# Audio tower on one core: the input in token layout as well, block softmax within a partition, six stages in flight

**Profiler page.** One profiled execution on the slowest core, in us unless ns is written; L12 is line 12 of the kernel. 1 busy time (PEld: TensorE's weight loads), 2 busy tenths in 40 slices (PEclk: granted clock), 3 DMA queues, 4 the chain that ended last, 5 costly groups with the idle time before them and its releaser, 6 DMA issues. The chain is left out here.

```text
span 778.7 us, 11223 instructions
## 1 busy us (share of the span) xinstructions
PE 644.8 (83%) x3080; PEld 368.5 (47%) x3080; DVE 596.5 (77%) x1368; ACT 401.5 (52%) x1000; POOL 380.1 (49%) x546
## 2 busy tenths in 40 slices
PE   0658988898888898898888888988889889889498
PEld 0334454455445445445445544544544544554253
DVE  3476779779778878877977977887887897778552
ACT  2525556465465555645646646555564564642222
POOL 2474635645654653663563564465466356322131
PEclk9988999999999999999999999999999999999789
DMA  8702063023113203303302311320330330100000
GB/s 330 284 36 88 28 229 122 21 102 122 59 63 121 99 22 121 111 10 121 118 21 104 121 64 57 121 102 20 121 111 10 121 92 29 61 7 1 17 0 0
DMA packets 22959, 65.98 MB, mean 85 GB/s; under 512 B 3472, under 2 KB 9952, under 8 KB 22432
## 3 DMA queue, kind: packets, MB, share of 16 engines
q1 hardware_dynamic: 22944, 65.80, 24.6%
HBM read 62.57 MB, written 3.09 MB: 84 GB/s over the span
## 5 line engine op out<-in xcount | busy, mean ns | idle before, releaser
L719 PE MATMUL psum<-mats,aT 128*128 128x512 f32 x288 | 132.4, 610 | 2.7 <-ACT aT L541 0.7
L382 POOL TENSOR_TENSOR products<-xx,wproj 128x1024 f32<-128x1024 f32 x48 | 113.8, 2372 | 11.9 <-DMA xx<-in_x 11.9
L925 DVE CUSTOM_DVE_ANT_0 product<-xx,wproj,wproj_b 128x256 f32<-128x256 f32 x192 | 103.3, 592 | 11.8 <-DMA xx<-in_x 10.9
L934 DVE TENSOR_TENSOR max<-xx 128x2048 f32<-128x2048 f32 x24 | 92.5, 3856 | 0.0
L678 PE MATMUL psum<-xx,spread 128*32 128x512 f32 x768 | 88.6, 602 | 3.8 <-POOL spread L397 3.6
L702 PE MATMUL psum<-mats,stats 128*128 128x256 f32 x288 | 68.5, 387 | 27.4 <-ACT stats L526 26.8
L497 ACT ACTIVATE xx<-xx 128x4096 f32<-128x4096 f32 x24 | 86.6, 3608 | 0.0
L412 POOL TENSOR_TENSOR oT<-qs,aug 128x512 f32<-128x512 f32 x24 | 30.4, 1265 | 114.1 <-DVE qs L1049 114.1
L719 PEld LDWEIGHTS psum<-mats,aT 128*128 128x128 f32 x288 | 53.7, 193 | 63.9 <-issue 58.9
L506 ACT ACTIVATE products<-products 128x256 f32<-128x256 f32 x192 | 76.7, 401 | 12.4 <-POOL products L385 12.4
L368 POOL TENSOR_TENSOR ve<-mv,const 128x1 f32<-128x1 f32 x96 | 18.4, 191 | 125.0 <-DVE mv L990 125.0
(11 more groups left out here) (170 smaller groups left out, 1286.2 us busy)
## 6 DMA issues: line engine op xcount, KB each, us to landing
xx<-in_x SPq DMA_DIRECT2D x92, 512.0 KB, 5.7
mats<-in_mats SPq DMA_DIRECT2D x1, 3596.0 KB, 19.5
pos<-in_L_tok_pos_emb SPq DMA_DIRECT2D x48, 64.0 KB, 2.7
tower_out<-h SPq DMA_DIRECT2D x47, 64.0 KB, 2.0
experts<-in_experts SPq DMA_DIRECT2D x1, 2048.0 KB, 8.4
rows<-in_rows SPq DMA_DIRECT2D x1, 1796.0 KB, 11.7
xx<-in_zeros SPq DMA_DIRECT2D x2, 512.0 KB, 4.3
xx<-in_experts SPq DMA_DIRECT2D x1, 1024.0 KB, 4.8
```

What stands on the lines that cost most here:

```text
L382: pool.tensor_tensor(product[:], xx[p][:, 0, part * JR * D:(part + 1) * JR * D].rearrange("p (j d) -> p j d", j=JR), wproj[:].rearrange("p ...
L719: last = pe.matmul(to, aT[:, c, :], w[:, c, :], start=(c == 0), stop=(c == 1))
L925: last = dve.tensor_tensor_reduce(out=product[:, c % JR, :], in0=xx[p][:, 0, c * D:(c + 1) * D], in1=wproj[:], scale=1.0, scalar=wproj_b[: ...
L934: dve.tensor_tensor(max2[:], rows[:, :, 0:2 * D], rows[:, :, 2 * D:4 * D], ALU.max).then_inc(S["maxed2"], 1)
```

**Starting point.**

| what | value |
|---|---|
| time, median of 3 runs (lowest to highest) | 779.26 us (778.46 to 779.36) |
| the profiled execution's own time | 780.75 us |
| its span | 778.7 us |
| busy: TensorE (PE) | 644.8 us (83%) |
| busy: VectorE (DVE) | 596.5 us (77%) |
| busy: ScalarE (ACT) | 401.5 us (52%) |
| busy: GpSimd (POOL) | 380.1 us (49%) |
| granted TensorE clock, mean | 0.978 |
| DMA | 65.98 MB, mean 85 GB/s |

**Task.**

```python
blocks = x.reshape(B, n_blocks, 16, D)                       # B = 64, n_blocks = 47, D = 256
w = softmax(einsum('bnkd,do->bnko', blocks, w_proj_w)[..., 0] + w_proj_b[0], axis=-1)
wmean = einsum('bnk,bnkd->bnd', w, blocks)
wvar = einsum('bnk,bnkd->bnd', w, (blocks - wmean[:, :, None, :]) ** 2)
stats = concatenate([wmean, sqrt(wvar + 1e-8), blocks.max(axis=2)], axis=-1)
h = layernorm(stats @ s_proj_w + s_proj_b) * ln_g + ln_b + pos_emb
...
q, k, v = (a @ Wq + bq), (a @ Wk + bk), (a @ Wv + bv)        # a = layernorm(h), 8 heads of 64
attn = softmax(sum(q * k, per head) * scale, over heads)
state = decay * state + (1 - decay) * attn * v               # one step for each token
o = (q * state + sigmoid(q * aug)) @ Wo + bo
h = h + layernorm(o) * ln_scale + ln_bias
...
out = h + silu(z @ sw1.T) * (z @ sw3.T) @ sw2.T              # z = layernorm(h)
out[first 8 tokens] += routed experts                        # top 2 of 8, tokens in sorted order
```

**Patch.**

- The input is loaded twice: into `xt` with a whole token (16 rows) on one partition, and into `xx` as before, with its partitions in another order.
- All 16 dot products of a token run on VectorE, from `xt` and a copy of the weights in PSUM. Logit maximum, exponentials and their sum stay within a partition, and so does the block maximum, in four halvings. The TensorE steps and the VectorE steps that crossed partitions go, and GpSimd's products and ScalarE's sums with them.
- ScalarE copies the exponentials into the layout of `xx` by 16 small instructions a tile; the division by their sum is made after the weighted sums.
- The bias matmuls of two projections go: ScalarE writes the bias into PSUM, and the matmuls add to it.
- `hold_clock`, matmuls without use, goes.
- The attention weights are divided within the instruction that multiplies them with the values; one step of the state moves from VectorE to GpSimd.
- Six tiles are in flight after the load (`at(1)` to `at(6)`), and each engine has a new order. `experts` is loaded late, into `xt`; the output store and the loads share one queue in a new order.

```diff
+LAGS = 6
+        xt = [sb(f"xt{i}", P, BLOCK * D) for i in range(2)]
...
 # loads (SyncE)
+            def load_token_rows(tile):
+                t, p, n = tile
+                done(sp, "maxed8", tile, 2)
+                for tl in range(2):
+                    sp.dma_start(xt[p][tl * CLIPS:(tl + 1) * CLIPS, :],
+                                 x[:, bass.ds((2 * t + tl) * BLOCK, BLOCK), :].rearrange("b r d -> b (r d)")).then_inc(xt_in[p], 16)
+            def load_block_rows(tile):
+                done(sp, "summed", tile, 2)
...
-                                 src.rearrange("b (q j) d -> b q (j d)", q=Q)).then_inc(x_in[p], 16)
+                                 src.rearrange("b (q j) d -> q b (j d)", q=Q)).then_inc(xx_in[p], 16)
+            def window_of_loads(at, k):
+                if at(6):
+                    store(at(6), 1 if is_tile(at(6), TILES - 1) else 2)
+                if at(0):
+                    load_last_token_rows(at(0)) if is_tile(at(0), TILES - 1) else load_token_rows(at(0))
+                if at(1):
+                    load_pos(at(1))
+                if at(0):
+                    load_last_block_rows(at(0)) if is_tile(at(0), TILES - 1) else load_block_rows(at(0))
...
 # GpSimd: products() goes
+            def decay_state(tile):
+                done(pool, "stated0", tile)
+                pool.tensor_tensor(decayed[:], state[tile[1]][:, :, 0:CLIPS], decay[:], ALU.mult).then_inc(S["decayedd"], 1)
+            # order: decay_state(5) residual_bias(5) carry_state(4) add_aug(5) spread_weights(2) add_pos(3)
+            #        rstd_of(2, 5) rstd_of(0, 3) rstd_of(3, 5) rstd_of(1, 3)
...
 # ScalarE: sum_products() goes
-                act.activation(expo[:], shifted[:], ACT.Exp).then_inc(S["exped"], 1)
+                act.activation(expo[tile[1]][:], logit[:], ACT.Exp, bias=neg_lmax[:, 0:1], accum_out=expo_sum[:, 0:1]).then_inc(S["exped"], 1)
+            def place_weights(tile):
+                done(act, "exped", tile)
+                done(act, "spreaded", tile, 1)
+                for s in range(ST):
+                    for q in range(Q):
+                        last = act.activation(weight[q * BL:(q + 1) * BL, s * JR:(s + 1) * JR],
+                                              expo[tile[1]][s * BL:(s + 1) * BL, q * JR:(q + 1) * JR], ACT.Copy)
+                last.then_inc(S["spaced"], 1)
+                act.activation(mean_var[:, 0, :], sums[:, 0:D], ACT.Identity, scale=inv_sum[:, 0:1])
+                act.activation(mean_sq[:], sums[:, 0:D], ACT.Square, scale=inv_sum[:, 0:1]).then_inc(S["msqed"], 1)
+            def seed_token(tile):
+                act.activation(token_p[:, 0:D], sproj_b, ACT.Copy).then_inc(S["seeded0"], 1)
+            # order: attention_in(4) augment_tanh(5) gate_and_tanh(6) evacuate_a(4) seed_out(5) evacuate_g(6) evacuate_q(4)
+            #        squares(1) exp_logits(1) exp_scores(4) ffn_in(5) mean_and_square(2) place_weights(1) seed_token(2)
+            #        evacuate_maxima(2) evacuate_z(5) evacuate_stats(2)
...
 # TensorE: logit_max_rows(), block_max_cols(), block_sums(), hold_clock() go
                 for c in range(6):
-                    last = pe.matmul(bank[4][:, 0:D], stats[p][:, c, :], sproj[:, c, :], start=(c == 0), stop=False)
-                last = pe.matmul(bank[4][:, 0:D], ones[0:1, :], sproj_b[0:1, :], start=False, stop=True)
+                    last = pe.matmul(token_p[:, 0:D], stats[p][:, c, :], sproj[:, c, :], start=False, stop=(c == 5), skip_group_check=True)
+            # transpose_maxima: 2 transposes for 8
+            # order: project_stats(3) transpose_a(4) ffn_up3(6) query(4) transpose_g(6) project_out(5) ffn_down(6) key(4)
+            #        weighted_sums(2) value(4) transpose_maxima(2) transpose_z(5) transpose_stats(2) transpose_u(4)
+            #        transpose_q(4) ffn_up1(5)
...
 # VectorE
-                    last = dve.tensor_tensor_reduce(out=product[:, c % JR, :], in0=xx[p][:, 0, c * D:(c + 1) * D], in1=wproj[:],
+                    last = dve.tensor_tensor_reduce(out=product[:, j, :], in0=xt[p][:, c * D:(c + 1) * D], in1=wproj_p[:, 0:D],
+            def maxima8(tile):
+                dve.tensor_tensor(max8[:], xt[p][:, 0:half], xt[p][:, half:], ALU.max).then_inc(S["maxed8"], 1)
+            def maxima1(tile):    # three more halvings: 1024, 512 and 256 elements
+            def logit_max(tile):
+                dve.tensor_reduce(neg_lmax[:], logit[:], AX.X, ALU.max, negate=True).then_inc(S["lmaxed"], 1)
+            def invert_sum(tile):
+                dve.reciprocal(inv_sum[:], expo_sum[:]).then_inc(S["rdenned"], 1)
-                dve.tensor_scalar(attn[:], e_score[:], s_inv[:, 0:1], None, ALU.mult).then_inc(S["attned"], 1)
+                dve.scalar_tensor_tensor(out=u, in0=qvu, scalar=s_inv[:, 0:1], in1=e_score, op0=ALU.mult, op1=ALU.mult)
+            # order: dots(1, 0) odd_state(5) dots(1, 1) query_state(5) silu_a(6) silu_b(6) dots(1, 2) token(3) dots(1, 3)
+            #        attention_out(5) invert_sum(2) attention_scale(5) result(6) token_scale(3) residual(5) logit_max(1)
+            #        norm_stats(3, 5) key_query(4) scores(4) maxima1(2) variance(2) token_out(3) head_sum(4) norm_mean(1, 3)
+            #        weigh_value(4) maxima8(1) even_state(4)
```

More of the change, by code:

```diff
@@ L127, in audio_tower @@
         xx = [sb(f"xx{i}", P, 2, ST * JR * D) for i in range(2)]
+        xt = [sb(f"xt{i}", P, BLOCK * D) for i in range(2)]
+        experts = xt[0]
+        w1, w3 = views(experts, [(2, E, HID), (2, E, HID)])
         product = sb("product", P, JR, D)
[L129 to L134, removed]
+        max8, max1 = sb("max8", P, BLOCK // 2 * D), sb("max1", P, D)
+        logit, neg_lmax = sb("logit", P, BLOCK), sb("neg_lmax", P, 1)
+        expo = [sb(f"expo{i}", P, BLOCK) for i in range(2)]
+        expo_sum, inv_sum = sb("expo_sum", P, 1), sb("inv_sum", P, 1)
+        weight = sb("weight", P, ST * JR)
         spread = sb("spread", P, ST, JR, BL)
@@ L226, in done @@
             value = tile[0] + 1 - lag
-            if isinstance(value, int) and value < 1:
-                return
+            if isinstance(value, int):
+                if value < 1:
+                    return
+                value = min(value, TILES)
             eng.wait_ge(S[name], value)
@@ L234, in tile_of, with window, periods, is_tile @@
             return (2 * h + c, c % 2, h + c // 2)
[L236 to L243, removed]
-                for c in range(2):
-                    period(tile_of(h, c), tile_of(h, c - 1), tile_of(h, c - 2))
-            period(*tiles(TILES))
-            period(*tiles(TILES + 1))
+        def window(k):
+            return lambda lag: tile_of(0, k - lag) if 0 <= k - lag < TILES else None
+        def periods(eng, period, between=None):
+            for k in range(LAGS):
+                period(window(k), k)
+                if between:
+                    between(k)
+            with eng.Fori(LAGS // 2, TILES // 2) as h:
+                for c in range(2):
+                    period(lambda lag: tile_of(h, c - lag), None)
+            for k in range(TILES, TILES + LAGS):
+                period(window(k), k)
+                if between:
+                    between(k)
+        def is_tile(tile, n):
+            return isinstance(tile[0], int) and tile[0] == n
+        def block_ready(eng, tile):
+            t, p, n = tile
+            if is_tile(tile, TILES - 1):
+                eng.wait_ge(last_xx_in, 16 * 7)
+            else:
+                eng.wait_ge(xx_in[p], 16 * ST * (n + 1))
+        def token_ready(eng, tile, part):
+            t, p, n = tile
+            if is_tile(tile, TILES - 1):
+                eng.wait_ge(last_xt_in, 16 * 3)
+            elif is_tile(tile, 0) and part < Q - 1:
+                eng.wait_ge(first_in[part], 32)
+            else:
+                eng.wait_ge(xt_in[p], 32 * (n + 1))
         def routed_tiles(eng, routed):
@@ L283, in load_last_x, with load_last_block_rows @@
+            def load_last_block_rows(tile):
+                p = tile[1]
+                start = (NBLK - 1) * BLOCK
+                full = (Q - 1) * JR
+                left = (ROWS - start - full) * D
+                done(sp, "summed", tile, 2)
                 for bh in range(2):
+                    clips = slice(bh * BL, (bh + 1) * BL)
                     cols = xx[p][:, 0, bh * JR * D:(bh + 1) * JR * D]
-                    for q in range(Q - 1):
-                        sp.dma_start(cols[q:P:Q, :], x[bh * BL:(bh + 1) * BL, start + q * JR:start + (q + 1) * JR, :]
-                                     .rearrange("b j d -> b (j d)")).then_inc(last_in, 16)
@@ L288, in load_last_x @@
[L288 to L294, removed]
+                    sp.dma_start(cols[0:(Q - 1) * BL, :],
+                                 x[clips, start:start + full, :].rearrange("b (q j) d -> q b (j d)", q=Q - 1)).then_inc(last_xx_in, 16)
@@ L325, in _ @@
[L325 to L343, removed]
```

(259 more changed lines are left out.)

421 lines of the change are left out of this document (123 added, 298 removed).

**Forecast.** The prediction took a loop through TensorE and ScalarE, about 23 us, 24 us with waits, to bound the period. Saving 4.3 us on 24 tiles, 779 - 103 gave 676 us; it predicted 675 us, 645 to 715.

**Outcome.** Slower: a run takes 20.5% more time than it did.

The changed kernel takes 936.98 us (median; 933.71 to 946.68), the kernel before 779.09 us: a ratio of 1.2049, 95% interval 1.1957 to 1.2141. It is 158 us slower. The profiled execution has a span of 944.7 us, 166 us more than before.

The account below looks back on a forecast made before the run.

Parts of the forecast that it names:

- both copies double the 81 GB/s: Input loads: loading the input twice doubles the 81 GB/s; if the token load then needs 16 us, the period returns to 28.5 us.
- The strongest way to a slower kernel: Load queue: next tile's token load waits behind an old tile's mid-period store; period 28.5 us, end about 790 us; slower: 0.06.
- A period of 24 us from the compute engines: Steady period: a loop of about 23 us, with waits 24 us, where the kernel before took 28.28 us.
- the forecast's loop through the compute engines: Within a period: TensorE to the weighted sums 15 us, ScalarE's remainder 8 us, about 23 us together.
- 21 forecast: VectorE's work a period: near 21 us, from 23.4 us, gaining eight dots (4.3 us) and losing other steps.
- 20.5 forecast: TensorE's work a period: near 20.5 us, from 24.6 us, without hold_clock (about 2.2 us), transposes, biases and small softmax matmuls.
- the 2048-element maximum: VectorE: much of the maximum's 4.1 us goes, as most of it was taken to be waiting for GpSimd's products.
- 0.22 taken: ScalarE: 16 copies at the exponential's 0.22 us each, 3.5 us, between the weighted sums and the statistics opening TensorE's next round.
- no net cost: Pipeline start and end: the deeper pipeline's extra periods are short, with only some stages in them, and cost nothing net.
- 103: Whole kernel: 4.3 us saved on each of 24 tiles, 103 us off 779 us.

**Why the prediction was wrong.**

The forecast was a faster kernel, 675 us; the changed kernel took 937 us, against 779 before. The main cause is the load of the input into the old buffer `xx`, the block load. Its source was reordered so that the outermost dimension is 4, and it then runs on 4 of the 16 DMA engines: 105 GB/s at a DMA share of 0.26, about 20 us for the 2.1 MB of a tile, where the load of before moved 322 to 365 GB/s at a share near 1. With that load alone cut so that it spreads over all engines, the same bytes to the same places, the kernel took 735.6 us, 201 us less.

- **The step that failed: "both copies double the 81 GB/s".** The 81 GB/s are the mean rate of the one load in the middle of the kernel before. So the two loads were priced by their bytes alone, and the block load's time on the engines stood in the sum at nothing. The diff showed the letters "q b" for "b q", and that was read as an order of partitions without a price. Here it set how many engines work. In a period of the changed kernel all engines were busy for 12 us, mostly with the token load, and then only four for 21 us, with the block load: 33 us, throughout which the four are busy (the share never fell below 0.25), and over 17 periods in the middle the mean is 32.3 us. It took both loads: the kernel before with its one load in the same slow order took 801 us (779 before), with no slower a pace, and the changed kernel with the block load still on four engines, but without the second copy's loads from the third tile on, took 794 us.
- **The strongest way to a slower kernel, the token load behind the store, 790 us: the wrong load.** That way had the engines wait for the token load, into `xt`. In the changed kernel VectorE waited 48.3 us for it in all, ScalarE 314.8 us for the block load. With the token load moved ahead of the store and the block load left on four engines, the kernel took 960 us. With the block load spread, the same move was worth 36.6 us (735.6 to 699.0). The place in the queue counted only once the engines were free.
- **A period of 24 us from the compute engines: near, and in part by luck.** With the block load spread the period in the middle was 24.6 us, but waits for a load stand in it, which the forecast's loop through the compute engines doesn't have: VectorE's for the token load, 64.5 us in 16 waits, 4 us a period. With the token load ahead as well it was 22.7 us, so the compute engines needed a little less than forecast. In that kernel VectorE was busy 347 of 400 us, 19.7 us a period (21 forecast), and TensorE 348, 19.8 us (20.5 forecast); the 2048-element maximum took 2.28 us for 4.09, the 16 copies 0.20 us each (0.22 taken).
- **The deeper pipeline's "no net cost": the way to the first result was mis-sized by 48 us.** With the block load spread, the first tile's result still came at 151.5 us, for 103.4 before, and the results after it gained 90 us (542.6 for 632.3), not 103. The 48 us are most of the way from 675 to 735.6. Not all of it is the depth: some 25 us had passed by the first tile's statistics matmuls (67.9 us for 43.0), after ScalarE had stopped 24.4 us for the second tile's block load; the other 23 come in the stages behind, and no run separates depth, order and loads. The changed kernel as it was had its first result at 227.3 us.
- **The clock was not priced.** `hold_clock` went without a price. The granted clock stood at 0.79 in the middle of the changed kernel (1.00 before), and at 0.50 (1.2 of 2.4 GHz) after each stop for the block load; a matmul of the statistics took 475 ns on average for 387. The clock followed the stops: without `hold_clock`, but with the block load spread, the mean in the middle was 0.94. Shorter falls were left there (0.50 to 0.52 from 360 to 366 us, after TensorE had been busy for 1.9 of the 4 us from 356 to 360), just where the statistics' matmuls run, which took 500 ns on average.

Open: what the start would cost in another order of the first loads, whether the slow block load would cost less ahead of the store, and how much of the removal of `hold_clock` is felt in what remains, were not tried.

**What to carry to other kernels.**

When a load's access pattern is turned, look at its outermost dimension before its bytes: the DMA share that stood at a flat quarter here while the kernel waited was four engines at full work, not a light load. Add up what each DMA engine carries in a period, over all loads, and compare that with the period; a slow load that hides behind a long period (801 us with the slow order alone) comes out when the period is shortened or a second load shares its engines. Price the way to the first result apart from the steady pace.

**What the runs showed of the hardware that was not expected.**

The queue that issues the loads (SPq, SyncE's) is held up too. The four issues of one block load, before and in the changed kernel (start and length in us):

```profile
377.98 2.80 SPq L274 DMA_DIRECT2D xx<-in_x  x4
```

```profile
393.82 17.40 SPq L321 DMA_DIRECT2D xx<-in_x  x4
```

So 2.8 us became 17.4 us (11.0 to 17.8 in five neighbouring periods), and they stand in the chain of waits as time of that queue, 13% of the span. What comes behind them in the queue starts later: at the start one block load's four issues took 36.1 us, and the next token load was issued only then:

```profile
36.31 36.08 SPq L321 DMA_DIRECT2D xx<-in_x  x4
72.44 5.40 SPq L304 DMA_DIRECT2D xt<-in_x  x2
```

With all 16 engines busy (share near 1.0) the rate was 322 to 365 GB/s in the middle of the kernel before, whose loads cover 128 partitions, but 205 to 264 GB/s in the kernel with the spread block load, whose transfers cover 64 or 32 partitions each. In the trace's packet records a packet of 4,096 bytes took a median of 0.16 us in the loads over 128 partitions, on four engines as on all, and 0.27 us in the spread kernel; a packet of the token load, 16,384 bytes, took 1.28 us. The Trainium skill, "SBUF — State Buffer", section on the DMA port swizzle, says that such a transfer reaches only half of the memory's 16 ports. The lower rate points the same way, though it is more than half; no run here separates it from other reasons.
